# Reading the query parts of an attention stage back with a repeated source: one transfer into 48, 32 or 16 partitions

**Trace summary.** One profiled execution on the slowest core, in us unless ns is written; L12 is line 12 of the kernel. 1 busy time (PEld: TensorE's weight loads), 2 busy tenths in 40 slices (PEclk: granted clock), 3 DMA queues, 4 the chain that ended last, 5 costly groups with the idle time before them and its releaser, 6 DMA issues. The chain is left out here.

```text
span 1069.0 us, 22853 instructions
## 1 busy us (share of the span) xinstructions
PE 923.4 (86%) x7726; PEld 724.2 (68%) x7726; DVE 641.3 (60%) x1736; ACT 493.5 (46%) x1123; POOL 236.3 (22%) x198
## 2 busy tenths in 40 slices
PE   6599999999983848979999999877879999999994
PEld 6489999999982632333444344326769999999994
DVE  6765566655424768757777777307765755567540
ACT  6144344543433430545656666663524454444540
POOL 0133343433420450000000000000014333443322
PEclk9999999999995875889999999998569999999997
DMA  9232454324417168950000000001804433544324
GB/s 330 98 92 49 116 128 117 86 62 118 89 21 208 38 148 110 124 115 2 0 1 1 0 0 1 1 1 26 299 26 124 118 79 68 123 123 118 78 26 104
DMA packets 60607, 90.04 MB, mean 84 GB/s; under 512 B 7793, under 2 KB 53105, under 8 KB 59953
## 3 DMA queue, kind: packets, MB, share of 16 engines
q1 hardware_dynamic: 45200, 68.43, 23.2%
q0 software_dynamic: 15360, 20.98, 11.6%
HBM read 67.90 MB, written 26.21 MB: 88 GB/s over the span
## 5 line engine op out<-in xcount | busy, mean ns | idle before, releaser
L1406 ACT ACTIVATE a_probs<-a_score 128x512 f32<-128x512 f32 (+3 forms) x384 | 174.1, 490 | 134.6 <-PE a_score L1312 102.1
L1421 DVE TENSOR_REDUCE a_piecemax<-a_mscore 128x1 f32<-128x512 f32 (+3 forms) x384 | 193.4, 551 | 64.1 <-PE a_mscore L1297 33.4
L1293 PE MATMUL a_mscore<-kt,qt 104*128 (+3 forms) x384 | 129.8, 357 | 19.6 <-SPq L1238 15.2
L1309 PE MATMUL a_score<-qt,kt 104*128 (+3 forms) x384 | 127.8, 339 | 16.8 <-ACT a_probs L1406 7.1
L702 DVE SCALAR_TENSOR_TENSOR hlo_a<-up_a,hhi_a 128x320 fp32r<-128x320 f32 x128 | 62.1, 490 | 85.5 <-ACT hhi_a L526 84.7
L702 DVE SCALAR_TENSOR_TENSOR hlo_b<-up_b,hhi_b 128x320 fp32r<-128x320 f32 x128 | 62.1, 490 | 85.3 <-ACT hhi_b L526 84.6
L1309 PEld LDWEIGHTS a_score<-qt,kt 104*128 (+1 forms) x384 | 37.1, 97 | 108.4 <-ACT a_probs L1406 54.6
L442 PE MATMUL down_a<-w2hi_a,hhi_a 128*128 128x256 f32 x320 | 92.2, 288 | 0.0
L442 PE MATMUL down_b<-w2hi_b,hhi_b 128*128 128x256 f32 x320 | 92.2, 288 | 0.0
L442 PE MATMUL down_b<-w2hi_b,hlo_b 128*128 128x256 f32 x320 | 90.5, 283 | 0.0
L442 PE MATMUL down_a<-w2hi_a,hlo_a 128*128 128x256 f32 x320 | 90.5, 283 | 0.0
(11 more groups left out here) (266 smaller groups left out, 2216.0 us busy)
## 6 DMA issues: line engine op xcount, KB each, us to landing
w1raw_a<-in_L_ffn_w SPq DMA_DIRECT2D x8, 1024.0 KB, 6.5
w2raw_a<-in_L_ffn_w SPq DMA_DIRECT2D x8, 1024.0 KB, 5.7
w1raw_b<-in_L_ffn_w SPq DMA_DIRECT2D x8, 1024.0 KB, 6.8
w2raw_b<-in_L_ffn_w SPq DMA_DIRECT2D x8, 1024.0 KB, 5.6
q_parts<-p_parts SPq DMA_DIRECT2D x4, 768.0 KB, 3.9
qt<-q_parts SPq DMA_DIRECT2D x6, 512.0 KB, 19.9
qt<-q_parts SPq DMA_DIRECT2D x6, 384.0 KB, 14.9
X<-in_L_attn_x SPq DMA_DIRECT2D x4, 512.0 KB, 5.7
```

Of the source, the lines that this page charges most:

```text
L1293: mm = pe.matmul(mscore[m % NM][:, 0:w], qt[:, n * GROUP + hh, i * P:(i + 1) * P], kt[:, n, k0:k0 + w], start=True, stop=True)
L1309: mm = pe.matmul(score[s % NS][:, 0:w], kt[:, n, j * P:(j + 1) * P], qt[:, n * GROUP + hh, q0:q0 + w], start=True, stop=True)
L1406: act.activation(probs[t % 2][hh][:, 0:w], score[s % NS][:, 0:w], ACT.Exp).then_inc(expd, 1)
L1421: dve.tensor_reduce(piecemax[:, hh, t:t + 1], mscore[m % NM][:, 0:MAX_PIECES[t][2]], AX.X, ALU.max, negate=True).then_inc(reduced, 1)
```

**Starting point.**

| | us |
|---|---|
| median of 3 runs | 1067.91 |
| lowest, highest | 1067.86, 1068.45 |
| span of the profiled execution | 1069.0 |
| TensorE busy in it | 923.4 (86%) |
| VectorE busy in it | 641.3 (60%) |
| ScalarE busy in it | 493.5 (46%) |

**Reference program.**

```python
def attn(x, Wq, Wk, Wv, Wo):          # x is the layer-normed input
    q, k = rope(heads(x @ Wq, 16)), rope(heads(x @ Wk, 4))     # head dim 16
    v = heads(x @ Wv, 4)
    k, v = repeat(k, 4, axis=1), repeat(v, 4, axis=1)
    s = einsum('bhqd,bhkd->bhqk', q, k) / 4 + alibi            # 1024 x 1024 a head
    w = softmax(where(causal, -inf, s))
    return einsum('bhqk,bhkd->bhqd', w, v) @ Wo

x = x + 0.5 * moe(layernorm(x))
x = x + attn(layernorm(x))
x = x + 0.5 * moe(layernorm(x))
```

**Change tried.** For each part, the one, two or three transfers from the same source into successive 16 partitions of `qt` become one transfer into all of them, whose source carries a leading dimension of step 0 that repeats it. The keys' transfers stay. The counts of the semaphores that say that all has landed follow (nine transfers become six).

```diff
@@ project
-            sp.wait_ge(s_load, 16 * (4 + PARTS + sum(MEETS)))
+            sp.wait_ge(s_load, 16 * (4 + 2 * PARTS))
@@ load_parts, for each part
         sp.dma_start(kt[row:row + n, first:last, :],
                      k_dram[b, 0:meets, :, :, groups].rearrange("m e j h t -> (m e j) h t")).then_inc(loaded, 16)
-        for m in range(meets):
-            sp.dma_start(qt[row + m * HD:row + (m + 1) * HD, first * GROUP:last * GROUP, :],
-                         q_dram[b, part, :, :, heads].rearrange("e j h t -> (e j) h t")).then_inc(loaded, 16)
+        src = q_dram[b, part, :, :, heads].rearrange("(o e) j h t -> o (e j) h t", o=1)
+        sp.dma_start(qt[row:row + n, first * GROUP:last * GROUP, :],
+                     src.to_broadcast([meets, HD, (last - first) * GROUP, SEQ])).then_inc(loaded, 16)
         row += n
@@ attend
-            LOADS = PARTS + sum(MEETS)
+            LOADS = 2 * PARTS
```

**Forecast.** The read-back of the parts was taken to set the pace. Terms of about +3, +11 and +14 us gave +28, up to +62 if copies slow each other; it took +40 and predicted 1108 us, range 1085 to 1137.

**Outcome.** Run time went up by 5.7%.

The changed kernel takes 1129.49 us (median of 4 runs, 1126.76 to 1131.61) against 1068.18 us of the kernel before on the same chip: a ratio of 1.057, 95% interval 1.0542 to 1.0598, +61.3 us. The profiled execution has a span of 1129.5 us, 60.5 more than before.

A forecast was written before the change was run, and what follows sets the result against it.

The forecast's parts named there:

- its sentence from the Trainium skill: Loads of the query parts: a leading zero-stride broadcast of c copies confines a transfer to at most c engines.
- The three waits that it named: TensorE's waits before the change: end of project 15.2 us, load of groups 1 to 3 0.9, shift transfer 5.5.
- The sum: Added time at 24.4 GB/s an engine: group 0 about +3, groups 1 to 3 +11, batch 1 +14; +28 us.
- two copies that slow each other: In the part loads, two copies slow each other as 16 engines in 16 partitions did: up to +62 us.
- this term: Load of groups 1 to 3: first engine carries some 0.85 MB, 35 us in place of 23.5, so +11.
- The strongest way to the other side: Part loads: all 16 engines write 48 partitions faster, waits of 5.5 and 0.9 us vanish, 1061 us; faster given 0.12.

**Why the kernel got 61 us slower, and what the prediction had wrong.**

**The cause.** The changed kernel loads a part of the queries that is needed two or three times in one transfer. The new source's leading dimension is the number of copies, 3 or 2, and the transfer is dealt to that many DMA engines instead of 16. In the load of groups 1 to 3 the share of busy DMA engines fell from 0.97 to 0.19 and then 0.06 (3 engines of 16, then one), and the rate from 118 to 57 GB/s. TensorE waits longer in three places: +7.1 us for the end of the projection, +23.5 for the load of groups 1 to 3, +30.9 for the shift transfer that stands behind the load of batch 1. That is +61.5 us, and the medians differ by 61.3. With the same transfer, the same bytes and the same repeated reading, but the step of 0 behind the 16 rows, so that the leading dimension is 16, the kernel took 1059.2 us. With a leading dimension of 3 or 2 that reads other rows in place of copies it took 1127.4 us, within the range of the changed kernel's own runs (1126.8 to 1131.6). So the leading dimension decides, and that a row is read three times costs nothing that can be seen. The kernel of 1059.2 us also laid the copies of a row into neighbouring partitions; but with copies woven into every second partition and a leading dimension of 2 the share stayed at 0.13 and the kernel took 1134.1 us, so weaving alone does not bring the engines back.

The prediction said as much, and its sentence from the Trainium skill ("DMA: Bandwidth & Descriptors", Rules for kernel authors: a leading zero-stride broadcast of c copies confines a transfer to at most c engines) agrees with the share of 0.19 here, where the copies are three, and with 0.12 to 0.13 in the kernels that load them in pairs. The kernel that read other rows shows that the step need not be zero.

**The direction, the places and the range were right.** The three waits that it named, for the end of the projection, for the load of groups 1 to 3 and for the shift transfer, are the three that grew, and their growth is the whole difference. 1129.5 us lies in the range of 1085 to 1137.

**The size was the step that failed.** The sum gave each of the few engines the 24.4 GB/s that one of 16 reaches in a transfer to 128 partitions, which came to +3, +11 and +14, +28 us in all; measured were +7.1, +23.5 and +30.9, each twice as much or a little more. The prediction named the way this could happen, two copies that slow each other, and priced it at up to +62, which is what came. But it gave no working for the 62 and forecast +40, between the two; no row was read that tells them apart. So the range was right because it took the other case in, not because the sum was.

What the terms lacked, as the runs showed it:

- *Two of the three copies share a way into SBUF.* Copies 0 and 2 of part 0, which is loaded three times, lie 32 partitions apart. In the load of groups 1 to 3 a row of 24 KB takes 0.91 us in the engine that has no such partner and 1.81 to 1.93 us for most rows in the two that have one. So the first engine's two copies take about 16 x 1.82 + 16 x 0.91 = 43.7 us, not the 32 us that 0.79 MB at 24.4 GB/s would take. That is +11.7 of the 12.5 us by which this term was too small. In the load of batch 1 a row of 32 KB takes 1.21 us alone; at twice that for the shared rows (most took 2.3 to 2.6) two copies take 58 us where the sum had 43, +15 of the 16.9 that were missing. The Trainium skill ("SBUF — State Buffer", Door 1: The DMA port swizzle) says that partitions 32 apart use the same one of 16 ports; the halved speed agrees, and 24,576 bytes in 0.91 us, 27.0 GB/s, agrees with the 27.2 GB/s a port that the page gives. With two copies of part 0 and the two of part 1 each loaded as a pair into 32 neighbouring partitions, and the third copy of part 0 by itself, most rows took 0.91 us in both engines, the two waits fell from 24.4 to 18.1 us and from 36.4 to 29.7 us, and the kernel took 1112.4 us. With the same pairs woven so that the two copies of a row are 32 apart it took 1134.1 us.
- *The rest is small in the changed kernel, but not with the pairs apart.* From the start of its first row to the end of its last the load of groups 1 to 3 took 46.9 us in the changed kernel. Beside the two copies, 43.7, that leaves 3.2 us for the first engine's small shares of other transfers, where the sum had about 3. With the pairs apart the load took 40.2 us, of which two copies at 0.91 us a row make 29.1: 11.1 us are left. There the third copy was another transfer that all 16 engines write into 16 partitions, and rows of such transfers took 2.4 to 3.5 us each in that kernel, not the 1.0 us of 24.4 GB/s. So the pairs won 14.6 us by not sharing and lost some 8 elsewhere, which fits the 6.3 us by which the wait fell; how the 8 us divide was not isolated. That is why the two waits there still stand 17.2 and 24.2 us above those of the kernel before, where the sum had +11 and +14.

**The strongest way to the other side was a real one, with another access pattern.** The prediction's rival (all 16 engines share the 48 partitions, the waits of 5.5 and 0.9 us vanish, 1061 us) came about in the kernel with the repeat behind the 16 rows: the loads at 163 and 150 GB/s in place of 118 and 116, 0.5 us left of the wait for the shift transfer, 1059.2 us. These two waits account for 5.9 of its 8.7 us gain; where the other 2.8 come from was not isolated. In the profiled executions that kernel is already 3.2 us ahead at a store that comes before its first changed transfer (376.67 us against 379.84), so some of it may be spread between executions.

**What to carry to other kernels.**

The shape of a transfer's access pattern sets how many DMA engines work on it: with a leading dimension of 3 or 2 the share was that of 3 or 2 engines of 16 (0.19, and 0.12 to 0.13). Put a repeat behind a dimension of 16, and lay the destination rows out to fit; the same idea was worth +61 us one way round and -8.7 the other. A steady DMA share of 0.19, 0.13 or 0.06 while TensorE waits for a load is the sign to look for: in these loads it was a count of engines.

**What the runs showed of the hardware that was not expected.**

- What a DMA engine reaches depends on where the others write. A 24 KB row into one partition took 0.91 us for an engine by itself, about 1.82 us for each of two engines whose copies are written 32 partitions apart, and 3.35 us where 16 engines write 16 neighbouring partitions: 27, 13.5 and 7.3 GB/s an engine. The load of groups 1 to 3 before the change was slow for that reason: 16 x 7.3 = 117 GB/s, beside the 118 measured, and the six rows of each engine at 3.35 us make 20.1 of its 23.5 us.
- Two engines whose copies are written 32 partitions apart need not stay in step: in the woven layout they moved 29 GB/s together at first and 48 later, with rows going from 1.9 to 0.92 us.
